# Second half of the first chunk's inner values rounded by VectorE in the feed forward stage

**Trace summary.** The page is one execution under the profiler, slowest core; times in us unless marked ns, Lnnn a source line. Parts: engine busy times, 40 slices in busy tenths (PEclk is TensorE's granted clock), DMA queues, the critical chain, the costliest instruction groups (busy, mean ns, idle before and its releaser), DMA issues. The chain is left out here.

```text
span 522.9 us, 10421 instructions
## 1 busy us (share of the span) xinstructions
PE 453.3 (87%) x4041; PEld 299.6 (57%) x4041; DVE 392.1 (75%) x729; ACT 246.7 (47%) x329; POOL 67.9 (13%) x119
## 2 busy tenths in 40 slices
PE   5887898789899899989989999998997787878775
PEld 1353366557577567757656775765675554433354
DVE  1355895947996998799699879969967356289977
ACT  1120364174457347445734744563373422258593
POOL 6000101010111102011110201111010010013300
PEclk9997789899999999999999999999999998999999
DMA  3779325156415605541670552144050050000004
GB/s 112 183 155 310 101 71 137 60 124 154 116 50 147 164 33 123 139 127 36 145 178 30 122 135 71 30 94 124 1 124 3 1 121 3 0 2 0 0 21 140
DMA packets 45091, 48.26 MB, mean 92 GB/s; under 512 B 5634, under 2 KB 38148, under 8 KB 45060
## 3 DMA queue, kind: packets, MB, share of 16 engines
q1 hardware_dynamic: 45006, 47.78, 35.5%
q10 hardware_dynamic: 54, 0.05, 0.0%
HBM read 18.03 MB, written 4.21 MB: 43 GB/s over the span
## 5 line engine op out<-in xcount | busy, mean ns | idle before, releaser
L700 DVE TENSOR_REDUCE negm<-score 128x4 f32<-128x1024 f32 x64 | 75.7, 1218 | 17.1 <-PE score L1128 16.0
L913 ACT ACTIVATE pt<-score 128x1024 f32<-128x1024 f32 x64 | 62.1, 1025 | 14.4 <-PE score L1159 13.6
L1083 PE MATMUL bank<-xt,wqkv 128*128 128x256 f32 x256 | 62.4, 393 | 1.6 <-ACT xt L884 1.6
L1083 PEld LDWEIGHTS bank<-xt,wqkv 128*128 128x128 f32 x256 | 47.8, 194 | 14.6 <-issue 7.7
L1128 PE MATMUL score<-ks,qs 96*128 96x256 bf16 x256 | 38.7, 285 | 15.1 <-DMA ks<-parts 7.7
L530 POOL TENSOR_TENSOR hb<-h,bproj 128x512 f32<-128x512 f32 x16 | 20.4, 1273 | 210.5 <-DVE h L744 134.3
L896 ACT ACTIVATE qkf<-bank,bqk 128x256 f32<-128x256 f32 x64 | 26.7, 467 | 30.1 <-PE bank L1083 30.1
L1159 PE MATMUL score<-qs,ks 99*128 99x256 bf16 x256 | 36.4, 280 | 5.0 <-DMA qs<-mt 2.8
L1128 PEld LDWEIGHTS score<-ks,qs 96*128 96x128 bf16 x256 | 22.1, 100 | 30.3 <-DMA ks<-parts 11.2
L918 ACT ACTIVATE kp<-kp,small 128x1024 f32<-128x1024 f32 x16 | 18.4, 1149 | 44.2 <-DVE kp L715 44.2
L1142 PE MATMUL heads_out<-pt,va 128*32 128x256 f32 x512 | 35.6, 397 | 0.0
(11 more groups left out here) (171 smaller groups left out, 854.2 us busy)
## 6 DMA issues: line engine op xcount, KB each, us to landing
qks<-parts SPq DMA_DIRECT2D x48, 256.0 KB, 4.3
xin<-in_x SPq DMA_DIRECT2D x8, 768.0 KB, 5.1
columns<-padded_gray SPq DMA_DIRECT2D x24, 256.0 KB
qs<-parts SPq DMA_DIRECT2D x48, 128.0 KB, 2.5
ks<-parts SPq DMA_DIRECT2D x48, 128.0 KB, 2.5
padded_gray<-gpad SPq DMA_DIRECT2D x8, 258.0 KB, 2.6
out_h<-hall SPq DMA_DIRECT2D x8, 256.0 KB, 2.1
wqkv<-in_L_attn_w_qkv SPq DMA_DIRECT2D x1, 768.0 KB, 6.8
```

What stands on the lines that cost most here:

```text
L700: v.tensor_reduce(negm[0][:, t, n:n + 4], score[g % 2][:, :, :].rearrange("p a (b s) -> p (a b) s", b=2), AX.X, ALU.max, negate=True).then ...
L913: a.activation(pt[:, g % 4].rearrange("p h t s -> p h (t s)"), score[g % 2][:, :, :], ACT.Exp).then_inc(exp_done, 1)
L1083: last = mm(dst[:, c * S:(c + 1) * S], wqkv[L][:, kc, col:col + P], xt[:, kc, :], start=(kc == 0), stop=(kc == KC - 1))
```

**Old kernel.**

| | before |
|---|---|
| median of 3 runs (lowest, highest) | 526.94 us (525.62, 527.33) |
| profiled execution: its own time, its span | 524.72 us, 522.9 us |
| TensorE matmul (PE) busy | 453.3 us, 87% |
| VectorE (DVE) busy | 392.1 us, 75% |
| ScalarE (ACT) busy | 246.7 us, 47% |
| GpSimd (POOL) busy | 67.9 us, 13% |
| mean granted TensorE clock, share of full | 0.977 |
| maximum known, first scaling starts | 496.94 us into the span |

**Task.**

```python
def _ste_round(v):
    return v + jax.lax.stop_gradient(jnp.round(v) - v)

def _act_fake_quant(x, clip_factor):
    scale = jax.nn.sigmoid(clip_factor) * jnp.max(jnp.abs(x)) / QMAX
    return jnp.clip(_ste_round(x / scale), -QMAX - 1.0, QMAX) * scale

xq = _act_fake_quant(x, clip_x[0])
gate = jnp.einsum('bsh,ih->bsi', xq, _weight_fake_quant(w_gate))
up = jnp.einsum('bsh,ih->bsi', xq, _weight_fake_quant(w_up))
h = _act_fake_quant(jax.nn.silu(gate) * up, clip_down[0])
return jnp.einsum('bsi,hi->bsh', h, _weight_fake_quant(w_down))
```

**Modification.** The rounding of the second half of chunk 0 is done by VectorE (`round_first`), with a semaphore of its own, `first_round`; ScalarE's scaling of chunk 1's second half and the clipping of chunk 0's second half wait for it. The counts on `h_round` are lowered by one where they follow. The scaling of `dcols_h` moves from ahead of the clipping to behind the clipping of chunk 0, and the spare matmuls ahead of chunk 1's products go from 8 to 6.

```diff
--- before.py
+++ after.py
@@ -1435,6 +1435,7 @@
         h_scaled = sem("ffn_h_scaled")
         second_scaled = sem("ffn_second_scaled")
         h_round = sem("ffn_h_round")
+        first_round = sem("ffn_first_round")
         hq_done = sem("ffn_hq_done")
         dcols_set = sem("ffn_dcols_set")
         down_ps = sem("ffn_down_ps")
@@ -1499,16 +1500,19 @@
 
             def scale_second(c):
 
-                act.wait_ge(h_round, c * 2)
+                if c == 1:
+                    act.wait_ge(first_round, 1)
+                else:
+                    act.wait_ge(h_round, c * 2 - 1)
                 a.activation(yh[:, 1, :], hid[:, c, HALF:2 * HALF], ACT.Identity, bias=small[:, 5:6],
                              scale=stat[:, 15:16]).then_inc(second_scaled, 1)
 
             def rounded(c):
-                for k in range(2):
-                    if k == 1 and c > 0:
+                for k in range(1 if c == 0 else 2):
+                    if k == 1:
                         act.wait_ge(second_scaled, c)
                     else:
-                        act.wait_ge(h_scaled, c + k + 1 if c == 0 else c + 2)
+                        act.wait_ge(h_scaled, 1 if c == 0 else c + 2)
                     if c > 0:
                         act.wait_ge(hq_done, c * 2 + (k - 1))
                     a.activation(zh[:, k, :], yh[:, k, :], ACT.Identity, bias=small[:, 6:7]).then_inc(h_round, 1)
@@ -1583,15 +1587,26 @@
                                            scale_x[1][:, m:m + 1], act_gate[:, m % GU, :], ALU.mult,
                                            ALU.mult).then_inc(hid_done, 1)
 
+            def rounds(c, k):
+                return 1 if c == 0 else c * 2 + k
+
             def scale_hidden(c, k):
                 if c > 0:
-                    dve.wait_ge(h_round, c * 2 + (k - 1))
+                    dve.wait_ge(h_round, rounds(c - 1, k))
                 v.tensor_scalar(yh[:, k, :], hid[:, c, k * HALF:(k + 1) * HALF], stat[:, 15:16], ROUND,
                                 ALU.mult, ALU.add).then_inc(h_scaled, 1)
 
+            def round_first():
+
+                dve.wait_ge(h_scaled, 2)
+                v.tensor_scalar(zh[:, 1, :], yh[:, 1, :], ROUND, None, ALU.subtract).then_inc(first_round, 1)
+
             def clip_hidden(c, k):
 
-                dve.wait_ge(h_round, c * 2 + (k + 1))
+                if c == 0 and k == 1:
+                    dve.wait_ge(first_round, 1)
+                else:
+                    dve.wait_ge(h_round, rounds(c, k))
                 if c >= 2:
                     dve.wait_ge(down_ps, c * 2 - 2)
                 v.tensor_scalar(hq[c % 2][:, k, :], zh[:, k, :], -QMAX - 1.0, QMAX, ALU.max,
@@ -1615,8 +1630,7 @@
             scales(1)
             for k in range(2):
                 scale_hidden(0, k)
-            v.tensor_scalar(dcols_h[:], dcols[:], stat[:, 17:18], None, ALU.mult).then_inc(dcols_set, 1)
-            dve.wait_ge(dcols_set, 1)
+            round_first()
             for c in range(CHUNKS):
                 for k in range(2):
                     clip_hidden(c, k)
@@ -1624,6 +1638,9 @@
                         scale_hidden(c + 1, k)
                     if c > 0:
                         output(c - 1, k)
+                if c == 0:
+                    v.tensor_scalar(dcols_h[:], dcols[:], stat[:, 17:18], None, ALU.mult).then_inc(dcols_set, 1)
+                    dve.wait_ge(dcols_set, 1)
             for j in range(2):
                 output(CHUNKS - 1, j)
 
@@ -1676,7 +1693,7 @@
                     last.then_inc(gu_ps, 1)
 
             def output(c):
-                keep_busy((20, 8, 3, 3)[c])
+                keep_busy((20, 6, 3, 3)[c])
                 pe.wait_ge(hq_done, c * 2 + 2)
                 for j in range(2):
                     if c >= 2:
```

**Estimate beforehand.** The prediction took ScalarE's string of roundings and scalings to bound the last 27 us. Its scaling of chunk 1 starting 1.1 us earlier moves the tail by about 1.1 us, from 526.94 to 525.85 us, between 524.9 and 526.9.

**Outcome.** New time over old: 0.9956, so close to no change.

| | before | after |
|---|---|---|
| median, same series (lowest, highest; runs) | 526.83 us (522.84, 531.63; 20) | 524.43 us (521.78, 529.72; 20) |
| ratio of the times, 95% interval | | 0.9956 (0.9937 to 0.9976) |
| profiled execution: its own time, its span | 524.72, 522.9 us | 524.13, 522.4 us |
| first scaling starts | 496.94 us | 497.53 us |
| last residual sum ends | 520.19 us | 519.62 us |

A forecast was written before the change was run, and what follows sets the result against it.

The forecast's parts named there:

- ScalarE sets the pace of the last stage: Last 27 us: everything hangs on ScalarE's string, about 4.64 us a chunk; moving one rounding of chunk 0 removes 1.52 us.
- VectorE's rounding of 1536 values: Second half of chunk 0, after VectorE's two scalings: estimated at 1.02 us from 694 ns for 1024 values, ending near 499.95.
- ScalarE's scaling of chunk 1: Last stage: would start at about 499.97 instead of 501.07, 1.1 us earlier, with chunk 1's rounding near 501.55.
- VectorE would keep up: Chunk 2's clipping has almost no slack (0.03 us), but VectorE's string starts about 1.1 us earlier and column scaling fits ahead.
- The rival: TensorE's 1.25 us gap before the first products grows 0.2 us, clock falls, 528.4 us; slower by over 0.3% got 0.07.
- The whole tail moves by 1.1 us: Everything after ScalarE's earlier scaling of chunk 1 in the last stage shifts by about 1.1 us, 0.2% of 526.94.
- the last one, from the stage to the kernel: Whole kernel: the tail's shift of about 1.1 us carried over to 526.94 us, giving 525.85 us, between 524.9 and 526.9.

**Why the mechanism was right and the total was not.**

The main cause of the gain is that ScalarE's string at the head of the last stage lost one rounding pass. ScalarE's first scaling of chunk 1 moved from 4.13 to 2.98 us after the stage's start, and the stage, from the first scaling to the last residual sum, went from 23.25 to 22.09 us: 1.15 us at the head, 1.16 us at the end. Three experiments hold this link, each with one profiled execution. With the pass given back to ScalarE and the rest of the change kept, the scaling started at 4.19 us and the stage took 23.30 us. With the column scaling put ahead of VectorE's rounding, the two were 3.24 and 22.36 us. With only the spare matmuls and the column scaling changed, they were 4.14 and 23.24 us. In all of them the stage lasts 19.1 us from the start of that scaling.

The prediction point by point:

- ScalarE sets the pace of the last stage, and one rounding of 1.52 us leaves its string: right, by the runs above.
- VectorE's rounding of 1536 values was put at 1.02 us, from a pass over 1024 values of 694 ns, for which proportion alone would give 1.04. It took 0.96 us. Proportion scales up the fixed part too: 512 more values cost 0.27 us, about 0.52 ns each, which leaves 0.16 us fixed. The Trainium skill, "VectorE: DVE Perf Modes", sections "What auto-detection actually checks" and "Side-by-side: where the cycles go for N=2048 bf16", has a pass with one f32 source, all in SBUF, take two elements for each cycle of 0.96 GHz with some 150 cycles to start; an estimate by it for 1536 values is 0.96 us, and the trace agrees. On ScalarE the same pass took 1.57 us, so the moved pass became cheaper as well as parallel. The Trainium skill, "ScalarE: Activation LUTs", section "What ACT_TABLE_LOAD costs", has ScalarE take one element a cycle at 1.2 GHz for f32 and bf16 alike, plus about 0.28 us when the bias is an operand; by that estimate 1.56 us, and the trace agrees.
- ScalarE's scaling of chunk 1 would start 3.03 us into the stage, its rounding 4.61, the first products 4.96, and their results be used at 7.66 us. Measured: 2.98, 4.56, 4.87 and 7.62 us.
- VectorE would keep up and the column scaling fit in: right. 1.15 us of waiting for ScalarE was left ahead of chunk 1's clipping.
- The rival, that the longer gap of TensorE drops its clock in the products: it did not happen. The gap grew from 1.25 to 1.32 us, and the products took 2.79 us before and after.
- The whole tail moves by 1.1 us: measured 1.16 us.

The step that failed is the last one, from the stage to the kernel. It took all that lies ahead of the stage as fixed, subtracted 1.1 us from the median of three runs and put a range of about 1 us around that. The time came out 1.4 us under the forecast and 0.5 us under the range. The mechanism was right; the term outside of the stage, set at zero without a reason, was 1.2 us in that series (2.40 us between the medians, 1.16 us of it in the stage). In the two later series of the same two kernels it came out at -0.2 and 0.9 us (medians 0.92 and 2.10 us apart), and in the two profiled executions before and after it was a loss, as the stage started 0.59 us later after the change. That term varies between executions of the same program. The changed kernel, run again unaltered, gave ratios of 0.9988 and 0.9958 after the first 0.9956, and in two of its traces the stage took 22.10 and 22.09 us but started at 501.06 and 496.64 us. The view of the cores in these two traces, with span and mean granted TensorE clock, and the part of each page with the granted clock in 40 slices, in tenths of full speed:

```profile
core 0: 525.9 us, clock 0.972
...
PEclk9996899799899999999999999999999999999999
```

```profile
core 0: 521.5 us, clock 0.979
...
PEclk9997799899999999999999999999999998999999
```

The spans differ by 4.4 us, and so do the starts of the stage. The first has the lower mean clock, with more dips early on: four of its first 12 slices are under 9 (6, 8, 7 and 8), against three (7, 7 and 8) in the second, which has a single 8 further on. Half of the 4.4 us arises in one place, from a normalization (`xn`) to a residual sum (`h`) on VectorE; the first execution, then the second:

```profile
135.78 0.73 DVE L652 TENSOR_SCALAR xn<-h,mv,rstd 128x256 f32<-128x256 f32 x2
137.16 2.35 DVE L700 TENSOR_REDUCE negm<-score 128x4 f32<-128x1024 f32 x2 [0.65 <-PE score L1128]
140.73 2.36 DVE L700 TENSOR_REDUCE negm<-score 128x4 f32<-128x1024 f32 x2 [1.22 <-PE score L1128]
143.44 0.69 DVE L750 TENSOR_TENSOR h<-bank,h 128x512 f32<-128x512 f32 x1 [0.35 <-PE bank L1091]
...
501.06 1.95 DVE L1596 TENSOR_SCALAR yh<-hid,stat 128x1536 f32<-128x1536 f32 x2
```

```profile
135.14 0.72 DVE L652 TENSOR_SCALAR xn<-h,mv,rstd 128x256 f32<-128x256 f32 x2
135.79 4.82 DVE L700 TENSOR_REDUCE negm<-score 128x4 f32<-128x1024 f32 x4
140.65 0.69 DVE L750 TENSOR_TENSOR h<-bank,h 128x512 f32<-128x512 f32 x1
...
496.64 1.95 DVE L1596 TENSOR_SCALAR yh<-hid,stat 128x1536 f32<-128x1536 f32 x2
```

The first takes 7.66 us for this and the second 5.51 us, as VectorE waits for TensorE in the first alone; the mean granted clock there is 0.79 (136 to 144 us) and 1.00 (135 to 141 us). The mean over the span does not set the time by itself: another run of the changed kernel had the span of 521.5 us at 0.970. The link from the clock to the time is one seen in the traces; no run changes the clock alone.

What stays open: the three sets of runs of the change together give a ratio of 0.9966, from about 0.9952 to 0.9980, or 1.8 us with 1.1 to 2.5 us. The 1.16 us of the stage (0.9978) lies within, near the edge. No trace shows a place where the change could save more: nothing it edits runs ahead of the stage, the stage of the changed kernel started at 497.53, 501.06 and 496.64 us against 496.94 before, two more spare matmuls leave the stage at 22.09 us and gave a ratio of 0.9981 (0.9960 to 1.0001), and the lesser parts alone gave 0.9988 (0.9964 to 1.0013). Scatter can account for the rest, but up to 1.3 us of effect outside of the stage is not ruled out.

**What to carry to other kernels.**

When two engines take turns on a string of passes, moving the one pass at its head whose input the other engine already has shortens the whole string by the difference of the start times, as long as that string sets the pace and the other engine keeps up; read the gain as the shift of the first dependent pass (4.13 to 2.98 us here gave 1.16 us). Measure such a gain within its stage, between two events of the trace, where it repeated within 0.01 us, rather than by whole runs that scatter over several microseconds. When a whole-run time is forecast, the range has to hold the scatter of everything ahead of the stage, also that of the median it starts from.

**What the runs showed of the hardware.**

Spare matmuls can cost time when the clock falls. TensorE runs nine of them, whose results are not used, ahead of the matmul that spreads the maximum to all partitions. In the profiled execution after the change they took 3.55 us; the input of that matmul was ready at 494.67 us, it started behind the spares at 496.08, and VectorE waited 2.08 us for it. In the execution before they took 2.12 us and the wait was 0.58 us. The timeline of the execution after the change, then of the one before:

```profile
492.74 3.55 PE L1657 MATMUL gu<-identb 128*128 128x512 bf16 x9 [1.95 <-DVE hid L1586]
...
494.51 0.16 DVE L1629 TENSOR_REDUCE stat<-hmax 128x1 f32<-128x8 f32 x1
...
496.08 0.64 PE L1716 MATMUL down<-ident,stat 128*128 128x128 f32 x2
...
496.75 0.29 DVE L1540 TENSOR_REDUCE stat<-down 128x1 f32<-128x128 f32 x1 [2.08 <-PE down L1716]
```

```profile
493.66 2.12 PE L1640 MATMUL gu<-identb 128*128 128x512 bf16 x9 [1.95 <-DVE hid L1582]
...
496.17 0.29 DVE L1536 TENSOR_REDUCE stat<-down 128x1 f32<-128x128 f32 x1 [0.58 <-PE down L1699]
```

In the windows view the mean granted clock from 492 to 497 us is 0.66 after the change and 1.00 before; 0.66 is a mix of the levels of 1.2 and 2.4 GHz. TensorE had sat idle for 1.95 us ahead of the spares in both executions, so the idle time alone doesn't decide it. In the unaltered repeats of the changed kernel the spares took 2.12 us, and it was 4.07 and 4.08 us from the start of the last inner values to the first scaling, instead of 5.58; in the execution with the pass given back to ScalarE the nine took 3.57 us again. So the profiled execution after the change lost 1.5 us ahead of the stage that other executions of the same kernel did not. The Trainium skill, "TensorE: Matmul & The Clock Gate", section "What's actually happening", says that the gate takes only the two levels and that the number of matmuls caught at the lower one changes between runs of the same kernel; on the second point these traces agree, with 3.55 and 2.12 us for the same nine matmuls of one program.
